# Diagonal parts turned by transposes into y's banks, and partial sums for one half of the channels in two runs

### Which function is being tuned?

```python
# x: (4096, 256) f32, adj: (4096, 4096) of 0 and 1, symmetric, with ones on the diagonal
deg = jnp.maximum((adj != 0).astype(jnp.float32).sum(-1), 1.0)
h = relu(layernorm(x));  A = adj + eye; d = rsqrt(A.sum(1))
x = x + leaky_relu((A * d[:, None] * d[None, :]) @ concat(h[:2048] @ weightr, h[2048:] @ weightd) + bias, 0.01)
h = relu(layernorm(x));  dis = (adj.sum(1) + 1e-8) ** -0.5
x = x + ((dis[:, None] * adj * dis[None, :]) @ h) @ W1.T + b1
h = relu(layernorm(x));  A = adj + eye; d = A.sum(0) ** -0.5
x = x + tanh(((d[:, None] * A * d[None, :]) @ h) @ W2.T + b2)
h = relu(layernorm(x));  A = adj + eye; dinv = rsqrt(deg)
pooled = (dinv[:, None] * A * dinv[None, :]) @ h + h
x = x + relu(pooled @ W3 + b3)
```

### Which lines change?

Four things change. (1) Partial sums are kept only for the second half of the channels, each chunk's in two runs: the second run's sum is added to the first in DRAM by an accumulating DMA. A burst has at most 7 steps up to row 13 and at most 5 from row 14 on. In all 127 steps are done behind the rows, 169 before. (2) Row 0 is weighed and used alone, ahead of row 1; the other rows stay in pairs. (3) In layer 3 the diagonal parts are turned by transposes into banks 4 and 5, which y uses otherwise, and VectorE adds them to the four sums. (4) After the stream each chunk does its first half of the channels whole and then what is left of the second half; ScalarE copies the first half out and VectorE adds the partial sums to the second.

```diff
-BURST = 7
-LENGTHS = (8, 10, 12, 14, 14, 14, 20, 21, 28, 28)
+BURSTS = (7, 5)
+UNITS = ((3, 1, 0, 8), (4, 1, 0, 10), (5, 1, 0, 12), (6, 1, 0, 14), (7, 1, 0, 16),
+         (3, 1, 8, 20), (4, 1, 10, 22), (5, 1, 12, 26), (6, 1, 14, 28), (7, 1, 16, 31))
...
-        there = 2 * (j // 2) + 2
+        there = 2 * (j // 2) + 2 if j > 0 else 1
...
-        while len(steps) < BURST and u < len(units) and at < min(units[u][2], there):
+        while len(steps) < BURSTS[j >= T // 2 - 2] and u < len(UNITS) and at < min(UNITS[u][3], there):
...
+                    if first > 0:
+                        before = [v for v in range(u) if UNITS[v][:2] == (ch, c)][0]
+                        pool.wait_ge(partial_stored[before % 2], 16 * (before // 2 + 1))
+                        pool.dma_start(partial_dram[ch - STREAMED, c], partial_out[:, u % 2, :], accum_op=ALU.add) \
+                            .then_inc(partial_stored[u % 2], 16)
...
-            untransposed_behind = {(3, 12): 0, (3, 20): 1, (3, 30): 2}
+            untransposed_behind = {(3, 4): 0, (3, 12): 1, (3, 22): 2}
...
+                for c in range(KT):
+                    first = first_left.get((ch, c), 0)
+                    for j in range(first, T):
+                        done = pool_half(acc(ch)[c], ch, c, j, j == first, j == T - 1)
+                        if c == 0 and (ch, j) in untransposed_behind:
+                            untranspose(untransposed_behind[ch, j])
+                    done.then_inc(acc_done, 1)
...
-                if ends and layer == 3 and k in DIAG_OF:
-                    pe.wait_ge(diag_part_in[i], 16)
-                    for q in range(CT):
-                        done = nc.tensor.matmul(bank[BANK_OF[k]][:, q * P:(q + 1) * P], diag_part(i, k)[:, q, :], ident[:, :],
-                                                start=False, stop=(q == CT - 1), skip_group_check=(k == 6))
...
+            def turn_diag(i, half):
+                pe.wait_ge(diag_part_in[i], 16)
+                if half == 1:
+                    pe.wait_ge(y_read, 3 * NCH + 2 * i)
+                else:
+                    pe.wait_ge(diag_taken, 2 * i + 1)
+                for k in range(KT):
+                    for q in range(CT):
+                        done = nc.tensor.transpose(bank[4 + k][:, q * P:(q + 1) * P],
+                                                   diag_parts[:, i, half, q, k * P:(k + 1) * P], ident[:, :])
+                done.then_inc(diag_turned, 1)
...
+                        if layer == 3 and k == 5:
+                            turn_diag(i, 0)
...
+                            if layer == 3 and k == 3:
+                                turn_diag(i, 1)
...
+            def add_diag(i, half):
+                dve.wait_ge(diag_turned, 2 * i + (1 if half else 2))
+                g_ = step_of(3, i)
+                if half:
+                    dve.wait_ge(sum_made, summed(g_, 1))
+                    dve.wait_ge(sum_copied, 3 * g_ + 2)
+                    V.tensor_tensor(sum_11[:, :], sum_11[:, :], bank[4][:, :], ALU.add)
+                    V.tensor_tensor(sum_12[:, :], sum_12[:, :], bank[5][:, :], ALU.subtract).then_inc(diag_taken, 1)
+                else:
+                    dve.wait_ge(sum_made, summed(g_, 4))
+                    V.tensor_tensor(sum_21[:, :], sum_21[:, :], bank[4][:, :], ALU.add)
+                    V.tensor_tensor(sum_22[:, :], sum_22[:, :], bank[5][:, :], ALU.add).then_inc(diag_taken, 1)
...
-            for side in range(2):
-                after(V.tensor_scalar(diag_scale[:, side, :], deg[:, :], 1.0, CODE if side == 0 else -CODE, ALU.add, ALU.mult))
+            V.tensor_scalar(diag_scale[:, :], deg[:, :], 1.0, CODE, ALU.add, ALU.mult)
...
             for j in range(T):
-                convert(j)
-                if j == 0:
-                    copy_hT(0)
+                convert(j, 0)
                 for u in copied_behind[j]:
-                    act.wait_ge(partial_summed, u + 1)
...
+                    copy_partial(u)
+                convert(j, 1)
+                if j % 2 == 0:
+                    copy_hT(j // 2)
...
-                for c in range(KT):
+                for c in range(KT if ch < STREAMED else 1):
+                    if ch >= STREAMED:
+                        act.wait_ge(acc_done, KT * (ch - STREAMED) + 1)
                     nc.scalar.copy(pooledT[:, ch % 2, c, :], acc(ch)[c][:, :]).then_inc(pooled_made, 1)
```

More of the change, by code:

```diff
@@ L74, in plan_partials @@
 def plan_partials():
-    halves = [(ch, 0) for ch in range(STREAMED, NCH)] + [(ch, 1) for ch in reversed(range(STREAMED, NCH))]
-    units = [(ch, c, n) for (ch, c), n in zip(halves[-len(LENGTHS):], LENGTHS)]
-    bursts, u, at = [], 0, 0
+    bursts, u = [], 0
+    at = UNITS[0][2]
     for j in range(T):
-        there = 2 * (j // 2) + 2
+        there = 2 * (j // 2) + 2 if j > 0 else 1
         steps = []
-        while len(steps) < BURST and u < len(units) and at < min(units[u][2], there):
+        while len(steps) < BURSTS[j >= T // 2 - 2] and u < len(UNITS) and at < min(UNITS[u][3], there):
             steps.append((u, at))
             at += 1
-        if u < len(units) and at == units[u][2]:
-            u, at = u + 1, 0
+        if u < len(UNITS) and at == UNITS[u][3]:
+            u += 1
+            at = UNITS[u][2] if u < len(UNITS) else 0
         bursts.append(steps)
-    assert u == len(units)
-    return units, bursts
+    assert u == len(UNITS)
+    return bursts
 def build(nc, x_in, adj, wr, wd, b0, w1t, b1, w2t, b2, w3, b3, out):
@@ L103, in build @@
         raw_dram = nc.dram_tensor("raw_blocks", (2, 2, P, SLAB), F8, kind="Internal").ap()
-        units, bursts = plan_partials()
-        first_left = {(ch, c): n for ch, c, n in units}
-        partial_dram = nc.dram_tensor("partial_sums", (len(units), P, CHUNK), F32, kind="Internal").ap()
+        bursts = plan_partials()
+        first_left = {(ch, c): n for ch, c, _, n in UNITS}
+        partial_dram = nc.dram_tensor("partial_sums", (NCH - STREAMED, KT, P, CHUNK), F32, kind="Internal").ap()
         field = sb("field", [P, 5 * REGION], F8)
@@ L196, in build @@
         diag_both = part(5 * CW, 2 * CW)
[L197 to L202, removed]
+        diag_parts = field[:, 2 * REGION:3 * REGION].bitcast(F32).rearrange("p (i t q c) -> p i t q c", i=NC, t=2, q=CT)
         ident = sb("ident", [P, P], F32)
@@ L306, in build @@
         slab_patched = sem("slab_patched")
+        diag_turned = sem("diag_turned")
+        diag_taken = sem("diag_taken")
         diag_part_made = sem("diag_part_made")
@@ L337, in rows_of, with weighed @@
             return a.rearrange("(t p) c -> p t c", p=P)[:, tile_of(ch):tile_of(ch) + CT, :]
-        def partials_up_to(ch):
-            return sum(1 for uch, _, _ in units if uch <= ch)
-        copied_behind = {j: [] for j in range(T)}
+        copied_behind, copied_last = {j: [] for j in range(T)}, []
         for j, steps in enumerate(bursts):
             for u, at in steps:
-                if at == units[u][2] - 1:
-                    copied_behind[min(j + 3, T - 1)].append(u)
+                if at == UNITS[u][3] - 1:
+                    (copied_behind[j + 3] if j + 3 < T else copied_last).append(u)
+        def weighed(j):
+            return j + 1 if j < 2 else j // 2 + 2
         def patched_up_to(m):
@@ L511, in rsqrt_var, with rsqrt_deg @@
                 pool.tensor_tensor(root[:, 2:4], radicand[:, 2:4], power[:, 2:4], ALU.pow).then_inc(pair_root_made, 1)
-            def rsqrt_deg(i):
-                pool.wait_ge(deg_pair_made, i + 1)
-                pool.tensor_tensor(root[:, 0:2], radicand[:, 0:2], power[:, 0:2], ALU.pow).then_inc(deg_root_made, 1)
+            def rsqrt_deg(j):
+                pool.wait_ge(deg_pair_made, weighed(j))
+                used = slice(j, j + 1) if j < 2 else slice(0, 2)
+                pool.tensor_tensor(root[:, used], radicand[:, used], power[:, used], ALU.pow).then_inc(deg_root_made, 1)
             rsqrt_var(0)
             for j in range(T):
-                if j % 2 == 0 and j // 2 + 1 < T // 2:
+                if j > 0 and j % 2 == 0 and j // 2 + 1 < T // 2:
                     rsqrt_var(j // 2 + 1)
@@ L524, in _ @@
                 pool.tensor_tensor(at, at, ident2[:, :], ALU.subtract, saturate=False).then_inc(diag_added, 1)
-                if j % 2:
-                    rsqrt_deg(j // 2)
+                if j < 2 or j % 2:
+                    rsqrt_deg(j)
+                if j == 0:
+                    rsqrt_var(1)
                 if j == T - 1:
@@ L529, in _ @@
                     pool.tensor_tensor(dinv[:, :], deg[:, :], power[:, 0:T], ALU.pow).then_inc(dinv_made, 1)
-                for u in copied_behind[j]:
+                for u in copied_behind[j] + (copied_last if j == T - 1 else []):
                     pool.wait_ge(partial_copied, u + 1)
-                    pool.dma_start(partial_dram[u], partial_out[:, u % 2, :]).then_inc(partial_stored[u % 2], 16)
```

(146 more changed lines are left out.)

35 lines of the change are left out of this document (20 added, 15 removed).

### What does the profiler show before the change?

The page is one execution under the profiler, slowest core; times in us unless marked ns, Lnnn a source line. Parts: engine busy times, 40 slices in busy tenths (PEclk is TensorE's granted clock), DMA queues, the critical chain, the costliest instruction groups (busy, mean ns, idle before and its releaser), DMA issues.

```text
span 968.7 us, 11921 instructions
## 1 busy us (share of the span) xinstructions
PE 926.0 (96%) x4742; PEld 471.3 (49%) x4742; DVE 489.6 (51%) x1033; ACT 317.5 (33%) x429; POOL 139.8 (14%) x178
## 2 busy tenths in 40 slices
PE   2789999999988999999999999999999999999996
PEld 1344555545444454545545454545545555554554
DVE  4443444337898667584846356472736440311314
ACT  6777777733443213131312132141404110100101
POOL 1122222223231101010111022121200000000000
PEclk9999999999999999999999999999999999999999
DMA  9999999956765675634452466555652676455511
GB/s 372 378 386 353 378 389 368 354 191 250 292 245 194 238 269 196 258 133 174 145 231 81 156 259 231 179 198 180 232 194 110 221 274 217 174 203 195 158 60 43
DMA packets 65974, 221.75 MB, mean 229 GB/s; under 512 B 4480, under 2 KB 43136, under 8 KB 44416
## 3 DMA queue, kind: packets, MB, share of 16 engines
q1 hardware_dynamic: 56480, 182.73, 52.2%
q0 software_dynamic: 5632, 34.61, 8.9%
q10 hardware_dynamic: 3808, 3.67, 1.1%
HBM read 163.84 MB, written 57.15 MB: 228 GB/s over the span
## 4 chain that ended last, share of the span: by engine, by line
PE 81%; DMA 8%; DVE 5%; ACT 3%; issue 2%; SPq 1%; POOL 0%; ACTq 0%; DVEq 0%
PE bank L807 58%; PE bank L657 13%; PE bank L757 6%; DMA arena<-in_adj 6%; PE bank L815 1%; ACT field L876 1%; PE bank L650 1%; DMA x_between_layers<-arena 1%; DVE arena L1169 1%; DMA field<-s_slabs 1%; DVE stats L1020 1%; DVE arena L1185 0%; DVE arena L1235 0%; DVE field L1103 0%; DMA arena<-in_x 0%
## 5 line engine op out<-in xcount | busy, mean ns | idle before, releaser
L807 PE MATMUL bank<-field 128*128 128x512 fp8e4 x2688 | 588.7, 380 | 3.1 <-DVE field L1103 2.9
L807 PEld LDWEIGHTS bank<-field 128*128 128x128 f16 x2688 | 263.4, 98 | 313.4 <-DVE field L1103 3.4
L657 PE MATMUL bank<-field 128*128 128x512 fp8e4 x1024 | 232.0, 384 | 4.8 <-ACT arena L897 4.2
L657 PEld LDWEIGHTS bank<-field 128*128 128x128 f16 x1024 | 101.1, 99 | 121.1 <-issue 5.9
L876 ACT ACTIVATE field<-arena,tiny 128x2048 fp8e4<-128x2048 f32 x64 | 128.1, 2001 | 48.1 <-DMA arena<-in_adj 48.1
L1265 DVE TENSOR_TENSOR arena<-bank,arena 128x512 f32<-128x512 f32 x48 | 32.9, 690 | 203.1 <-PE bank L815 76.8
L963 ACT COPY arena<-bank 128x512 f32<-128x512 f32 x36 | 20.5, 586 | 217.3 <-PE bank L807 193.7
L969 ACT ACTIVATE arena<-arena,pooled_unit 128x512 f16<-128x512 f32 x48 | 33.3, 718 | 178.1 <-DVE arena L1265 113.6
L929 ACT ACTIVATE arena<-arena,ln_bias,ln_scale 128x256 f32<-128x256 f32 x96 | 49.8, 589 | 70.2 <-DVE ln_bias L1197 70.2
L1270 DVE SCALAR_TENSOR_TENSOR arena<-arena,pooled_unit 128x512 f16<-128x512 f32 x48 | 34.9, 748 | 66.6 <-ACT arena L969 66.6
L757 PE MATMUL bank<-slots,arena 128*128 128x256 f16 x576 | 67.0, 273 | 1.0 <-DVE arena L1270 1.0
(11 more groups left out here) (104 smaller groups left out, 534.2 us busy)
## 6 DMA issues: line engine op xcount, KB each, us to landing
arena<-in_adj SPq DMA_DIRECT2D x64, 1024.0 KB, 7.2
field<-s_slabs SPq DMA_DIRECT2D x60, 1024.0 KB, 4.9
s_slabs<-field POOLq DMA_DIRECT2D x24, 1024.0 KB, 4.3
x_between_layers<-arena SPq DMA_DIRECT2D x24, 512.0 KB, 3.2
arena<-x_between_layers SPq DMA_DIRECT2D x24, 512.0 KB, 4.7
arena<-in_x SPq DMA_DIRECT2D x8, 512.0 KB, 4.9
s_slabs<-field SPq DMA_DIRECT2D x4, 1024.0 KB, 6.6
raw_blocks<-field SPq DMA_DIRECT2D x4, 1024.0 KB, 10.8
```

What stands on the lines that cost most here:

```text
L657: done = nc.tensor.matmul(bank_[:, :], g[:, j, s, c * P:(c + 1) * P], columns(ch, j), start=(first and s == 0), stop=(last and s == 1))
L807: done = nc.tensor.matmul(bank[BANK_OF[k]][:, :], t_at(layer, b)[:, T_PLACE[k], q, h, :], rhs[:, CHUNKS[layer - 1][b] * CT + q, :], start= ...
```

### How fast was the old version?

| what | value |
|---|---|
| time, median of 3 runs | 970.82 us (970.69 to 975.72) |
| profiled execution | 970.57 us, span 968.7 us |
| TensorE matmul busy | 926.0 us, 96% of the span, 4742 instructions |
| TensorE idle, 0 to 100 us of the span | 28.2 us |
| TensorE idle, 100 to 210 us | 0.0 us |
| TensorE idle, 210 to 300 us | 3.7 us |
| TensorE idle, 300 to 940 us | 3.0 us |
| TensorE idle, 940 to 969 us | 8.1 us |
| VectorE, ScalarE, GpSimd busy | 489.6, 317.5, 139.8 us |
| DMA share, 60 to 180 us | 0.98 to 0.99 |
| input products (L650), transposes of h (L641), in 16 pairs | 24.8 us, 10.8 us |
| line L807 (products of layers 1 to 3) | 588.7 us |

### What happened to the run time?

New time over old: 1.0068, so slower.

Over 16 runs of each, the kernel after takes 978.55 us (974.13 to 984.21), the kernel before 972.86 us (968.93 to 975.72): ratio 1.0068, interval 1.0053 to 1.0084. The medians lie 5.7 us apart, a quotient of 1.0058; a ratio of 1.0068 would be 6.6 us. The profiled execution after spans 974.6 us, before 968.7 us. The kernel after also spreads wider from run to run.

The account below looks back on a forecast made before the run. TensorE was taken to bound the kernel nearly everywhere, with the rows setting the pace in the stream. From 970.8 us, +14.6 for moved steps, -8.1 for diagonal parts and -5 for waits gave 972.3 us; predicted 972, range 964 to 979.

Parts of the forecast that it names:

- forecast of no change: Whole kernel: 972.3 us against 970.8, savings paying for moved work; chance 0.54 of staying within half a per cent.
- What the moved steps would cost: Stream and stage behind it: 84 matmuls, 19.0 us, move behind; the stream ends 4.4 us earlier; net +14.6 us.
- What the diagonal parts would save: Layer 3: 64 fp32 matmuls of 16.9 us give way to 64 transposes of 8.8 us, so -8.1 us.
- VectorE's sums: Layer 3: the sums VectorE gets in place of TensorE's matmuls are off the path, costing nothing.
- What the waits would give back: Behind the stream: longer covers and shared copies mostly remove two waits of 3.1 and 2.9 us, about -5 us.
- The forecast's sum: Whole kernel: 970.8 + 14.6 - 8.1 - 5 = 972.3 us.
- the kept waits: Chains behind the stream: if their waits stay, only the diagonal saving is left, 977.3 us; chance of slower 0.24.
- the likeliest case of 972: Whole kernel: 972 us, no change to speak of; chance of within half a per cent 0.54.
- the last accumulating store holding up ScalarE: Ahead of ScalarE's first bend: a hold-up there leaves only the diagonal saving, 977.3 us; chance of slower 0.24.
- The early first row: Start of the stream: TensorE starts some 3 us sooner but then waits for later rows, so worth nothing.

### Why the change was slower, and where the forecast of no change failed

**The outcome and its main cause.** The columns of the result come in eight chunks of 512; chunks 3 to 7 are finished behind the stream, the stage in which the rows of the adjacency arrive. The kernel went from 972.86 to 978.55 us because 42 steps of partial sums (84 matmuls of 512 columns) moved out of the stream, which ended only 3.5 us earlier for it, to the stage behind it, where TensorE is full, while a wait of 3 us that the longer stage would have covered was kept alive by the place of one copy in ScalarE's queue. Each half was tried by itself. With only the steps moved, in the kernel before, the time was 976.01 us, ratio 1.0041. With the whole change but that copy queued earlier it was 973.33 us, ratio 1.0011, where the change as it stands has 1.0068. The turned diagonal parts alone are a gain, 967.68 us, ratio 0.9955. The three differences, +4.0, +5.2 and -4.4 us, add up to +4.8, beside a measured +5.7. What is left of the change (each chunk's halves one after the other, the accumulating DMAs, the early first row) would then cost 0.9 us, or 1.7 us with the copy moved (973.33 against 972.06 + 4.0 - 4.4), and the scatter of the runs does not tell either from nothing.

**What the moved steps would cost: right in size, partly by luck.** The forecast said that 19.0 us of matmuls move and that the stream ends 4.4 us earlier, at 215.6 us, bound by the last weighed rows (g, at 207.9 us) and the 34 matmuls behind them, 7.7 us. In the trace 72 such matmuls take 15.70 us back to back, 0.218 us each, so 84 are 18.3 us. The stream's end went from 219.9 to 216.4 us, 3.5 us earlier: a net of +14.8 us against the +14.6 of the forecast. The bound was not quite the one named: the last g was ready at 207.2 us and the stream ended 9.2 us later, as TensorE was not yet done with the pair of rows ahead. Agreement to 0.2 us is luck, since this stage took 2.0 us longer in another execution whose stream has the same code as before. The idle time of TensorE while it waits for g rose from 11.6 to 20.8 us in the trace. The Trainium skill, "TensorE: Matmul & The Clock Gate", section "HAM oscillation — how this bites in real kernels", describes a kernel whose TensorE waits for DMA and then works at the lower clock. The trace agrees: 22 matmuls took 7.12 us after an idle time of 3.68 us and 4.91 us without one, and the mean granted clock of that stretch (140 to 180 us) was 0.91 where it had been 1.00 before the change, between the levels of 1.2 and 2.4 GHz. Most of this is hidden by the rows, which come no faster.

**What the diagonal parts would save: right in kind, too large.** The forecast took 8.1 us from the busy times, 16.9 us for the fp32 matmuls less 8.8 for the transposes. Measured alone it is 4.4 us (interval 3.1 to 5.7). Two terms were off. The busy time of a small group overlaps the matmuls beside it: by starts, a group of four fp32 matmuls takes 0.89 us and a group of eight transposes 0.88 us, so sixteen groups turned into eight save 7.2 us. And VectorE's sums, which the forecast put off the path, are not wholly off it: in the first block of layer 3 the two turns follow each other, and the second waited 1.5 us until VectorE had emptied the banks. Elsewhere no wait for these sums shows.

**What the waits would give back: this step failed.** The forecast said that the longer chains behind the stream and the copies shared between ScalarE and VectorE would remove most of two waits of TensorE of 3.1 and 2.9 us, some 5 us. The first, ahead of the transposes of chunk 6, went from 3.05 to 3.38 us; the second, early in layer 1, from 2.90 us to one of 2.22 and one of 0.60. The longer stage does remove the first: with only the steps moved, in the kernel before, TensorE runs through the transposes of chunk 6 with no idle time. The shared copies bring it back. ScalarE copies the first half of chunk 6 only after it has normalized chunk 5, which waits for VectorE's chain, and that chain starts only once TensorE has finished chunk 6. Moving the copy ahead of the normalizing brings the wait to 0.30 us. The forecast judged the amount of work of the two engines and not the order of their queues. The second wait the longer stage does not remove: with only the steps moved it is still 2.12 and 0.60 us.

**The sum.** The stage behind the stream grew by 16.6 us: 18.3 moved, 0.3 more wait, less 1.7 of matmuls and transposes that ran slow before (50 matmuls in 12.27 against 10.96 us, 8 transposes in 1.51 against 1.09), which makes 16.9. Layers 1 to 3 became 7.2 us shorter. The diagonal parts account for 5.4 of that, since with them alone this stretch fell from 671.4 to 666.0 us. The other 1.8 us lie mostly at the start of layer 1, where the 166 matmuls behind the second wait took 37.69 us before and 10.53 + 25.64 = 36.17 us after; the granted clock from 300 to 330 us was 0.94 before and is 1.00 after. With only the steps moved it is 1.00 too, and the stretch is 1.6 us shorter. So -3.5 + 16.6 - 7.2 = +5.9 us between the two traces. The forecast's sum was +1.5 us. The diagonal parts gave 2.7 us less than it had taken and the waits 5.2 us less; 3.5 us came back from matmuls that no longer ran slow, a term that it did not have.

The forecast named the kept waits as the way to a slower kernel, at 977.3 us, and gave it less weight than the likeliest case of 972; that way is what happened. That 977.3 lies so near 978.55 is in part luck: it starts from 970.8 us, the median of three runs, where 16 runs give 972.86, and its saving of 8.1 us and the slow matmuls it left out offset each other. The other way that it named, the last accumulating store holding up ScalarE, is not seen: ScalarE's idle time ahead of its first activation behind the stream is 3.45 us in both traces, and VectorE ends it.

**The early first row.** The forecast held it worth nothing. Without it the kernel took 981.27 us, ratio 1.0090 (1.0070 to 1.0110), beside 1.0068 (1.0053 to 1.0084). It may be worth something; the overlap of the intervals leaves that open. The accumulating DMAs were not varied by themselves. They are issued once in about three rows, and no wait of TensorE in the trace names them.

### What carries over to other kernels?

Work that fills an engine while it waits for data costs little there and its full length after the stream (here 18.3 us of matmuls left a stream that became 3.5 us shorter): weigh it by the idle time on both sides, not by the total. When a copy moves to another engine, read what stands ahead of it in that engine's queue and what that waits for; a queue in program order can carry one chain's delay into another, as here, where the copy's place in it was worth 5.2 us. Price small groups by the distance from start to start, since their busy times overlap their neighbours.

### What was not expected of the hardware?

A turn of one 128x128 fp32 tile takes 0.88 us for eight, 110 ns each, and an fp32 matmul by the identity of the same size 0.89 us for four, 223 ns each; the trace records such a matmul twice and a transpose once. A single idle time of 3.4 us can cost more than itself: in one profiled execution, of the kernel after but with its first row kept in a pair, the 8 transposes and 40 matmuls behind it took 12.7 us, with a mean granted clock of 0.88 from 300 to 330 us, and in the kernel after 9.9 us, with 1.00, and the same wait ahead of them. The 16 runs spread over 10.1 us after the change and over 6.8 us before; with only the steps moved, 10 runs spread over 9.3 us. That a kernel whose TensorE waits for its rows takes over their scatter would explain this, but it was not tested.
